# Reordering TensorE's work in every fourth group of a mixed LoRA feed-forward kernel

## The edit

In groups 4, 8 and 12 TensorE's order becomes mix of g + 2, LoRA-B of g - 1, the 32-row tiles, then the LoRA-A product of g and the base product. Before it was LoRA-A product of g, LoRA-B of g - 1, tiles, mix of g + 2, base product. ScalarE and VectorE take their halves of y in these groups ahead of the gating, and VectorE adds the result of g - 4 ahead of it too, and that of g - 3 behind it. Other groups are as before.

```diff
@@ -299,8 +299,11 @@
             mixed_hi(3)
             turned_hi(1)
             for g in range(2, GROUPS):
+                round_of_thirds = g % QUAD == 0
+                if round_of_thirds:
+                    mixed_hi(g + 2)
                 gate_ratio(g)
-                if g + 2 < GROUPS:
+                if g + 2 < GROUPS and not round_of_thirds:
                     mixed_hi(g + 2)
                 turned_hi(g)
 
@@ -423,9 +426,11 @@
             mixed_lo(3)
             turned_lo(1)
             for g in range(2, GROUPS):
+                round_of_thirds = g % QUAD == 0
+                if round_of_thirds:
+                    mixed_lo(g + 2)
+                    finish(g - QUAD)
                 top_two(g)
-                if QUAD <= g <= ALONE and g % QUAD == 0:
-                    finish(g - QUAD)
                 gating(g)
                 if QUAD <= g <= ALONE + 1 and g % QUAD in (1, 2):
                     finish(g - 3)
@@ -565,13 +570,13 @@
             lora(0, 0)
             for g in range(2, LAST):
                 round_of_thirds = g % QUAD == 0
+                if round_of_thirds:
+                    mix(g + 2)
+                    lora(g - 1, (g - 1) % QUAD)
+                    lora_thirds(range(g - QUAD, g), range(QUAD))
                 project(g)
                 if g == 2:
                     turn(1)
-                if round_of_thirds:
-                    lora(g - 1, (g - 1) % QUAD)
-                    lora_thirds(range(g - QUAD, g), range(QUAD))
-                    mix(g + 2)
                 if g >= QUAD:
                     pe.wait_ge(result_ready, g - QUAD + 1)
                 base_on_hi(g, g % QUAD)
```

## The computation

```python
# x: (64, 32, 512); condition: (64,); weights: (16, 32, 32)
y = jnp.einsum('bct,bcd->bdt', x, weights[condition])
xf = y.reshape(2048, 512)
base = xf @ base_W.T                        # base_W: (512, 512)
logits = xf @ gate_W.T                      # 28 experts
top_vals, top_idx = jax.lax.top_k(logits, 2)
top_probs = jax.nn.softmax(top_vals, axis=-1)
gate_full = zeros((2048, 28)).at[rows, top_idx].add(top_probs)
h = jnp.einsum('nd,erd->ner', xf, lora_A)   # rank 8, so 224 columns
h = h * (gate_full * 2.0)[:, :, None]
lora_out = jnp.einsum('ner,eor->no', h, lora_B)
out = x + (base + lora_out).reshape(x.shape)
```

## Baseline

| what | value |
|---|---|
| time, median of 3 runs | 115.79 us (115.68 to 116.5) |
| the profiled execution | 116.18 us, span 114.4 us |
| TensorE busy (matmul / weight load) | 110.6 us (97%) / 97.6 us (85%) |
| VectorE, ScalarE, GpSimd busy | 63.9, 38.0, 18.3 us |
| chain that ended last | PE 97%, DVE 0%, issue 0% |
| granted TensorE clock | full in all 40 slices |
| one 512-column matmul, start to start (41.10 to 41.33) | 0.23 us |

### Its profile

One profiled execution on the slowest core, in us unless ns is written; L12 is line 12 of the kernel. 1 busy time (PEld: TensorE's weight loads), 2 busy tenths in 40 slices (PEclk: granted clock), 3 DMA queues, 4 the chain that ended last, 5 costly groups with the idle time before them and its releaser, 6 DMA issues.

```text
span 114.4 us, 2148 instructions
## 1 busy us (share of the span) xinstructions
PE 110.6 (97%) x688; PEld 97.6 (85%) x688; DVE 63.9 (56%) x238; ACT 38.0 (33%) x105; POOL 18.3 (16%) x72
## 2 busy tenths in 40 slices
PE   6999999999999999999999999999999999999990
PEld 6999889889897888989897888989897898989890
DVE  2166996437456572745436664563616848573651
ACT  4078672505153130605052150605133240513130
POOL 3706797002021100202020200200000000000000
PEclk9999999999999999999999999999999999999999
DMA  1999999300000302010000222002000220700204
GB/s 52 301 355 403 389 389 390 135 3 0 0 6 28 148 8 95 0 67 30 0 0 0 99 85 79 21 0 92 0 0 0 92 97 4 271 0 0 92 34 153
DMA packets 6476, 11.19 MB, mean 98 GB/s; under 512 B 674, under 2 KB 1442, under 8 KB 6466
## 3 DMA queue, kind: packets, MB, share of 16 engines
q1 hardware_dynamic: 6464, 11.07, 26.6%
q10 hardware_dynamic: 2, 0.00, 0.0%
HBM read 6.87 MB, written 4.19 MB: 97 GB/s over the span
## 4 chain that ended last, share of the span: by engine, by line
PE 97%; DVE 0%; issue 0%
PE yT_ps L457 13%; PE out_ps L494 13%; PE out_ps L496 13%; PE out_ps L507 13%; PE hl_ps L470 6%; PE hl_ps L481 6%; PE hl_ps L474 6%; PE out_ps L525 3%; PE out_ps L529 3%; PE out_ps L526 3%; PE out_ps L531 3%; PE out_ps L535 3%; PE gT_ps L518 3%; PE gT_ps L552 3%; PE out_ps L546 1%; PE out_ps L538 1%
## 5 line engine op out<-in xcount | busy, mean ns | idle before, releaser
L494 PE MATMUL out_ps<-base_w_hi,y_hi 128*128 128x512 f32 (+1 forms) x68 | 25.9, 385 | 0.0
L496 PE MATMUL out_ps<-base_w_hi,y_lo 128*128 128x512 f32 (+1 forms) x68 | 25.5, 379 | 0.0
L315 DVE TENSOR_TENSOR y_lo<-yT_ps,y_hi 128x512 fp32r<-128x512 f32 x15 | 10.3, 689 | 26.2 <-ACT y_hi L238 26.2
L238 ACT CAST y_hi<-yT_ps 128x512 fp32r<-128x512 f32 x15 | 8.8, 587 | 43.8 <-PE yT_ps L457 43.8
L204 POOL COPY blocks<-mix_w 32x32 f32 x62 | 14.7, 237 | 50.2 <-PE yT_ps L457 45.8
L457 PEld LDWEIGHTS yT_ps<-blocks,x_all 128*128 128x128 f32 x120 | 16.6, 207 | 1.5 <-issue 0.7
L507 PE MATMUL out_ps<-base_w_lo,y_hi 128*128 128x512 f32 (+1 forms) x68 | 17.4, 380 | 0.0
L457 PE MATMUL yT_ps<-blocks,x_all 128*128 128x128 f32 x120 | 17.3, 293 | 0.0
L496 PEld LDWEIGHTS out_ps<-base_w_hi,y_lo 128*128 128x128 f32 x68 | 12.8, 188 | 2.0
L494 PEld LDWEIGHTS out_ps<-base_w_hi,y_hi 128*128 128x128 f32 x68 | 12.8, 188 | 2.0
L507 PEld LDWEIGHTS out_ps<-base_w_lo,y_hi 128*128 128x128 f32 x68 | 12.3, 188 | 2.4
(11 more groups left out here) (69 smaller groups left out, 140.4 us busy)
## 6 DMA issues: line engine op xcount, KB each, us to landing
x_all<-x SPq DMA_DIRECT2D x16, 256.0 KB, 8.1
out<-result SPq DMA_DIRECT2D x15, 256.0 KB, 2.0
base_w<-base_wT SPq DMA_DIRECT2D x4, 256.0 KB, 5.3
lb<-lora_b SPq DMA_DIRECT2D x2, 512.0 KB, 6.9
hl_w<-hl_wT SPq DMA_DIRECT2D x2, 252.0 KB, 4.2
out<-result SPq DMA_DIRECT2D x2, 128.0 KB, 1.7
mix_w<-mix_weights SPq DMA_DIRECT2D x1, 64.0 KB, 1.8
cond<-condition ACTq DMA_DIRECT2D x1, 0.2 KB
```

Of the source, the lines that this page charges most:

```text
L238: nc.scalar.copy(y_hi[g % Y_BUFS][:], yT_of[g]).then_inc(y_hi_ready, 1)
L315: nc.vector.tensor_tensor(y_lo[g % Y_BUFS][:], yT_of[g], y_hi[g % Y_BUFS][:].bitcast(F32), ALU.subtract).then_inc(y_lo_ready, 1)
L494: nc.tensor.matmul(out_ps[bank][:, cols], y_hi[i][:, k, :], base_w_hi[:, k, cols], start=(k == 0), stop=False)
L496: nc.tensor.matmul(out_ps[bank][:, cols], y_lo[i][:, k, :], base_w_hi[:, k, cols], start=False, stop=False)
```

## Measured

Run time went up by 0.6%.

| | before | changed |
|---|---|---|
| median, same chips | 116.14 us (115.33 to 116.54) | 116.87 us (116.28 to 119.95) |
| ratio to before | 1 | 1.006, 95% interval 1.0045 to 1.0076 |
| the profiled execution | 116.18 us, span 114.4 us | 117.17 us, span 115.4 us |
| TensorE busy | 110.6 us (97%) | 110.5 us (96%) |

The change makes the kernel 0.6% slower, 0.73 us between the medians. The granted TensorE clock is full (1.00) in both profiled executions. Over 20 executions the kernel before took 116.14 us, where the first three had given 115.79. The 119.95 us is one execution in a slower state (granted clock 0.986), which the ratio leaves out.

What follows compares the result with a forecast made beforehand. The prediction took TensorE, busy for 97% of the span, to bound the kernel. Three rounds of 0.15 us lost less 0.1 us won added about 0.1 us to 115.79, giving 115.9 us, range 115.2 to 116.8.

Steps and rivals of the forecast that it cites:

- That TensorE bounds and that only gaps can be won or lost: Whole kernel: TensorE is busy for 97% of the span, so only gaps between its instructions can change the time.
- the base product's wait for the old result: Base product behind VectorE's adding of the old result: hiding this wait wins about 0.1 us a round, 0.3 in all.
- LoRA-B would wait 0.1 to 0.2 us a round: Between turn and LoRA-B only the mix remains as cover, so TensorE waits 0.1 to 0.2 us per round.
- the low half: Low half of the turned gates: there at 60.17, while three LoRA-B matmuls bring TensorE to 60.11, a 0.06 us wait.
- the high half: High half of the turned gates: there at 59.33, before the mix would end at 59.42.
- the next turn, now straight behind the base product, has 0.3 us to spare: Gates of the same group must be ready when the base product ends; group 5's times leave 0.3 us.
- The sum: Net over three rounds: 3 x (0.15 - 0.1), about +0.1 us on 115.79.
- The other side: Turned-gate copies slip behind y copies on ScalarE and VectorE; LoRA-B waits for both halves, 0.5 us a round: 117.3 us.

## Afterwards

### Why the prediction was wrong

**The main cause.** In groups 4, 8 and 12 LoRA-B of the preceding group now follows its turn by 1.11 us instead of 1.63, and the turned gates are not ready early enough for that: ScalarE and VectorE, as before the change, first make the halves of y of the group whose mix ran ahead of the turn. TensorE loses about 0.25 us in each of the three rounds (from the turn of group 3, 7 or 11 to the next turn), 0.72 us in the trace and 0.73 us between the medians. With two LoRA-A matmuls put between the mix and LoRA-B the kernel took 115.99 us, ratio 0.9997 to the kernel before. With the turned halves made ahead of the halves of y on both engines the rounds fell from 7.31 to 7.06 us, where they had been 7.07 before the change.

**That TensorE bounds and that only gaps can be won or lost:** right. Removing the two waits alone brings the rounds back, with the new order of the matmuls kept.

**That the base product's wait for the old result might cost 0.1 us a round, and that 0.3 us would be won:** this step failed. The base product started 0.11 us behind the end of the add, and that was read as a wait that may bind. It did not: with 0.23 us of further matmuls put ahead of it in the kernel before, the three rounds grew by 0.67 us of the 0.69 added, so there was nothing to hide. It started where the mix let it, and the end of the add merely fell close to that.

**That LoRA-B would wait 0.1 to 0.2 us a round, taken as 0.15:** the place and the mechanism were right, but this was reckoned for the low half alone, and for it the size was right: making the low half earlier gave back 0.14 us (7.31 to 7.17). The step that failed is the high half, put at nothing because it was to be there at 59.33 us and the mix was to end at 59.42. It cost 0.11 us: that is what was left with the low half early (7.17), and gone with both early (7.06). Two things were missed. The weight load needs the data a load's time, 0.11 us, ahead of the matmul, which the sum counted for the low half only. And the mix was taken at 0.92 us, the distance behind the 32-row tiles, where its first load is uncovered (load and matmul both at 61.57); behind the turn, with no wait, LoRA-B began 1.03 us after the turn's start (58.56 to 59.59) and not 1.15. Of the 0.25 us, 0.22 are the two uncovered weight loads; only some 0.03 is real lateness of the data.

**That the next turn, now straight behind the base product, has 0.3 us to spare:** right. In group 8 gating ended at 65.81 and the turn began at 66.12.

**The sum:** +0.15 - 0.1 a round should have been +0.25 - 0. Three times that is 0.75, and 0.72 was measured, where the forecast had 0.15, rounded to 0.1. The rest of the way from 115.9 to 116.87 us comes from the kernel before, whose median over 20 executions was 116.14 us instead of 115.79.

**The other side**, that the turned copies slip behind the copies of y, so that LoRA-B waits for both halves, for 0.5 us a round: LoRA-B does wait for both halves, for half of that, but no copy slipped. They stood behind the copies of y before the change too, and are ready 1.06 us (high) and 1.90 us (low) behind the turn in both kernels; it is LoRA-B that moved towards them.

### What to carry to other kernels

On a saturated engine, just in time is late: if an operand that has to be loaded as weights is ready later than a load's time and the signal's ahead of its use, the load is no longer fully covered. (Here the load took 0.11 us and started 0.05 us behind the end of the copy it waited for.) Two such waits cost 0.11 and 0.14 us here, though the data were at most about 0.03 us late; where the data came 0.14 us ahead, as with the two moved LoRA-A matmuls, about 0.02 us was lost. Before shortening the distance between a producer and its use, look at what stands ahead of the producer's copies on the helper engines; here reordering the copies on both engines, or moving two matmuls, gave the whole loss back (rounds of 7.06 and 7.08 us, 7.07 before the change). And two events that fall close together in a trace are no proof that one waits for the other: 0.23 us of added work ahead of the suspected wait showed that it did not bind.

### What the runs showed of the hardware

A TensorE that waits can be shown as fully busy: rounds that are 0.25 us longer for the same matmuls are listed with 7.31 of 7.31 us busy. The signs are a weight load that starts together with its matmul and a distance of 0.34 us to the next start instead of 0.23.

A weight load without a wait starts while the matmul ahead of it runs: that of the fifth LoRA-B matmul in group 8 of the changed kernel at 60.87 us, with the fourth running since 60.76 and its own starting at 61.10. A load behind a wait starts with its matmul (60.76 for both). The Trainium skill (TensorE: Matmul & The Clock Gate, Step-by-step: what each phase is for) says that TensorE pulls weight loads ahead of running matmuls when their row groups do not conflict or when the load goes to a background weight buffer; this trace agrees for the loads without a wait, and no run here shows which of the two it was.

Behind the 32-row tiles the load of a full-height matmul is uncovered as well, in either order: the LoRA-A product of the changed kernel and its load both start at 61.86 (next start 0.34 us later, 0.23 further on), the mix of the kernel before and its load both at 61.57:

```profile
61.57 0.97 PEld L457 LDWEIGHTS yT_ps<-blocks,x_all 128*128 128x128 f32 x8 [0.25 <-issue]
```
